# Attention scores: key columns streamed three times, the scaled maximum on GpSimd, and no fillers between VectorE's rank steps

## What was changed

Each score product now reads the batch's 38 key columns three times over (a broadcast, no copy in memory) and writes 114 columns, its own tile and the two to the right; the later tiles overwrite these copies, and those behind the last tile are not read. The scaled maximum moves from VectorE's queue to GpSimd's, where it stands between `mask_q(n + 2)` and `mask_p(n)`. The three memsets in the rank steps are gone.

```diff
                     for i, (at, half) in enumerate(parts):
-                        ins = mm(ps(s, tile * T, (tile + 1) * T), qm[:, s, at:at + P],
-                                 kT[:, half * B * T + n * T:half * B * T + (n + 1) * T],
+                        keys = kT[:, half * B * T + n * T:half * B * T + (n + 1) * T]
+                        ins = mm(ps(s, tile * T, (tile + 3) * T), qm[:, s, at:at + P],
+                                 keys.unsqueeze(1).broadcast_to([P, 3, T]),
                                  start=(i == 0), stop=(i == len(parts) - 1))
...
                 done(1)
-                v.tensor_scalar(nb[:, s], mx[:, s, :, 0], -0.25, None, ALU.mult).then_inc(nb_ready, 1)
...
                 done(2)
-                plain()
...
                 done(3)
-                plain()
...
                 done(4)
-                plain()
...
+            def shift(n):
+                s = n % 2
+                pool.wait_ge(top_step, 6 * n + 1)
+                if n >= 2:
+                    pool.wait_ge(exp_ready, n - 1)
+                g.tensor_scalar(nb[:, s], mx[:, s, :, 0], -0.25, None, ALU.mult).then_inc(nb_ready, 1)
+
             mask_q(0)
             mask_q(1)
+            shift(0)
             for n in range(B):
                 mask_q(n + 2)
+                if n + 1 < B:
+                    shift(n + 1)
                 mask_p(n)
```

## The program it belongs to

```python
q = (x @ Wq.T).reshape(B, S, H, D).transpose(0, 2, 1, 3)      # B 16, S 38, H 16, D 16
k, v = ...                                                     # likewise
scores = jnp.einsum('bhqd,bhkd->bhqk', q, k) / jnp.sqrt(D)
kth = jax.lax.top_k(scores, S // 2)[0][..., -1:]
keep = (scores >= kth) & (scores >= thr)
attn = jax.nn.softmax(jnp.where(keep, scores, -jnp.inf), axis=-1)
out = jnp.einsum('bhqk,bhkd->bhqd', attn, v)
return out.transpose(0, 2, 1, 3).reshape(B, S, H * D) @ Wo.T + bo
```

## Where the time went without the edit

| what | before |
|---|---|
| median of three runs | 547.81 us (546.43 to 549.57) |
| the profiled execution's own time | 546.24 us |
| its span in the trace | 544.4 us |
| busy: TensorE / VectorE / ScalarE / GpSimd | 466.3 / 325.6 / 132.7 / 175.1 us |
| granted TensorE clock, mean | 0.853 |
| score products (L801), matrix products | 192, mean 382 ns |

### One profiled run, no edit

How to read it: one execution, slowest core, us unless ns; L and a number is a source line. 1 busy time by engine, 2 the same in 40 slices (tenths; PEclk the granted TensorE clock), 3 DMA queues, 4 the chain that set the end, 5 groups by cost and what they waited for, 6 DMA issues and landing times. The chain is left out here.

```text
span 544.4 us, 7336 instructions
## 1 busy us (share of the span) xinstructions
PE 466.3 (86%) x2348; PEld 336.0 (62%) x2348; DVE 325.6 (60%) x1232; ACT 132.7 (24%) x356; POOL 175.1 (32%) x190
## 2 busy tenths in 40 slices
PE   3974688989989995799978988895798999999996
PEld 2753245546545564454764778884555678989884
DVE  0277899999999879764481599999241511000102
ACT  1124123113121223352202533333204011212110
POOL 0106466676788756200131233331020120000003
PEclk9978699999999997699997855555555899999999
DMA  8922740301213002900019300000000022999003
GB/s 250 391 84 41 204 141 1 116 2 60 76 57 83 1 19 76 388 17 0 0 50 372 121 10 10 9 10 9 3 0 0 11 82 63 316 310 341 27 19 100
DMA packets 46130, 52.70 MB, mean 97 GB/s; under 512 B 19175, under 2 KB 39505, under 8 KB 45100
## 3 DMA queue, kind: packets, MB, share of 16 engines
q1 hardware_dynamic: 44076, 49.61, 29.0%
q0 software_dynamic: 480, 1.31, 0.9%
q10 hardware_dynamic: 1536, 1.31, 0.8%
HBM read 44.42 MB, written 9.90 MB: 100 GB/s over the span
## 5 line engine op out<-in xcount | busy, mean ns | idle before, releaser
L527 PE MATMUL psum<-r 128*128 128x80 f32 (+2 forms) x432 | 69.7, 319 | 0.7 <-ACT r L1116 0.7
L1763 POOL TENSOR_TENSOR sr<-r 128x512 f32<-128x512 f32 x38 | 48.8, 1284 | 44.1 <-DVE r L1389 44.1
L527 PEld LDWEIGHTS psum<-r 128*128 128x128 f32 (+1 forms) x432 | 57.0, 183 | 7.9 <-ACT r L1116 1.1
L1660 DVE TENSOR_TENSOR r<-r,psum 128x320 f32<-128x320 f32 x16 | 7.8, 488 | 76.7 <-ACT r L1214 76.7
L650 PE MATMUL psum<-r,ident 128*128 128x512 f32 x76 | 43.1, 650 | 11.7 <-POOL r L1751 11.6
L654 PE MATMUL psum<-r,ident 128*128 128x512 f32 x76 | 42.5, 641 | 10.5 <-DVE r L1376 10.0
L665 PEld LDWEIGHTS psum<-sr,ident 128*128 128x128 f32 x320 | 40.1, 192 | 8.9 <-issue 7.4
L801 PE MATMUL psum<-r 128*128 128x38 f32 x192 | 39.4, 382 | 4.0 <-POOL r L1802 3.2
L665 PE MATMUL psum<-sr,ident 128*128 128x128 f32 (+1 forms) x320 | 42.1, 277 | 0.5 <-POOL sr L1763 0.5
L801 PEld LDWEIGHTS psum<-r 128*128 128x128 f32 x192 | 37.4, 296 | 6.5 <-POOL r L1802 5.1
L1751 POOL TENSOR_TENSOR r<-r 128x512 f32<-128x512 f32 x38 | 40.1, 1057 | 0.0
(11 more groups left out here) (242 smaller groups left out, 844.3 us busy)
## 6 DMA issues: line engine op xcount, KB each, us to landing
r<-in_gate_up SPq DMA_DIRECT2D x8, 1024.0 KB, 6.2
r<-in_down SPq DMA_DIRECT2D x12, 512.0 KB, 8.8
packed_dram<-r SPq DMA_DIRECT2D x4, 768.0 KB, 3.2
r<-packed_dram SPq DMA_DIRECT2D x3, 768.0 KB, 5.2
xs_dram<-in_zero SPq DMA_DIRECT2D x16, 128.0 KB, 2.6
w1t<-in_gate_up SPq DMA_DIRECT2D x2, 1024.0 KB, 7.2
sr<-in_down SPq DMA_DIRECT2D x4, 512.0 KB, 9.2
w2t<-in_gate_up SPq DMA_DIRECT2D x2, 1024.0 KB, 8.7
```

Source lines behind the costliest of these rows:

```text
L527: ins = mm(dst, lhs(k), rhs(k), start=(k == 0), stop=(k == chunks - 1))
L1763: g.tensor_tensor(dst, s4(state[t % 2]), along_i(tcol(t, PR)), ALU.mult).then_inc(sr_ready, 1)
```

## On the chip

New time over old: 0.992, so faster.

The changed kernel takes 542.0 us (median of 20 runs, 540.86 to 547.02) against 546.65 us for the kernel before (20 runs, 545.65 to 549.93). The ratio is 0.992, with a 95% interval of 0.9900 to 0.9941: faster by 4.65 us. The profiled execution took 541.39 us, its span is 539.5 us.

The account below looks back on a forecast made before the run. The prediction took VectorE to set the pace through the sixteen batches, between about 310 and 380 us. It took 547.8 us less 2 for VectorE's shorter queue, with no clock gain, and predicted 546.0 us, range 537 to 555.

Parts of the forecast that it names:

- VectorE's queue: Batches on VectorE: removing the scaled maximum saves about 0.12 us each, the memsets almost nothing; 16 x 0.12, roughly 2 us.
- GpSimd's scaled maximum: In the batches: comes some 0.3 us later, but later work has over a microsecond to spare, so nothing reaches the end.
- the division for each third batch: VectorE between about 310 and 380 us: adds about a microsecond and a half to rank steps recurring every 4.46 us.
- The clock put at nothing: Batches, about 310 to 380 us: full clock slightly likelier than not, but worth little since VectorE leads.
- the only gain that it allowed from one: Projections behind the attention: if the clock stays up into them, a better end near 538 us.
- The way to slower: Batches: clock stays at 0.50, TensorE becomes the pace, each batch 0.5 us longer, 8 us less 2, about 554 us.
- The stages behind: After the batches: TensorE idles 6.8 us before the last batches' turns; output projection probably starts at half clock anyway.

## Review

### Why the direction and the range held, and the size came out short

**Outcome.** The time fell by 0.8% (546.65 to 542.0 us), from two separate gains: VectorE's queue is shorter by 0.117 us per batch, 1.76 us in all, and TensorE's clock no longer falls behind the first two batches' score products, which brings VectorE's first mask 1.5 to 3.1 us sooner. The forecast was 1.8 us (547.8 to about 546), inside the range given (537 to 555) and on the right side, but under half of what came. The forecast held the first gain only; as the range is 18 us wide, that it held says little.

**VectorE's queue: as forecast.** The prediction priced the scaled maximum at 0.12 us per batch, since it overlaps its neighbours, and the memsets at almost nothing, about 2 us in all. From the first batch's mask to the last, the kernel before takes 72.35 us, the changed one 70.59: 1.76 us, or 0.117 per batch. With the keys read once as before and only VectorE's queue changed the stretch took 70.58 us; with the memsets alone taken out it took 72.20 us and the kernel 547.28 us against 546.89. So nearly all of this part, 1.62 us (72.20 less 70.58), is left for the scaled maximum, whose place between the first rank step and the first replacement went to GpSimd (0.23 us there, off the path). Two side readings were off without touching the sum. GpSimd's scaled maximum was to come 0.3 us later; against the start of the first rank step it starts 0.68 us behind it in place of 0.62 (371.86 less 371.18, and 371.86 less 371.24). And the division for each third batch, put at a microsecond and a half, lengthens its batch by 1.22 us (361.92 to 367.60 us in the chain of the kernel before, less 4.46): its instructions last 0.45 and 1.01 us, but overlap their neighbours.

**The clock put at nothing: the step that failed.** The prediction said that a higher clock in the batches is worth little because VectorE leads there, and its sum held no term for the clock; the only gain that it allowed from one lay in the projections behind the attention. In the later batches the clock did rise, which the prediction thought slightly likelier than not, from 0.50 to 0.71 over 340 to 380 us, and was worth nothing: with the keys tripled from the third batch on, it was 0.71 there too, and first to last mask took 70.56 us, as with none tripled (70.58). But the reasoning looked only at the steady stretch from 310 us. At the start of the pipeline TensorE does the first two batches' scores and then projects the values for all batches; ScalarE copies the five pieces of the values out, and only then batch 1's scores, for which VectorE waits. There TensorE is the pace. In the kernel before, the clock fell behind 24 back-to-back passes of 38 columns, and the projection ran at 0.72 on average (302 to 308.1 us) and took 6.25 us. With 114 columns it stayed at 1.00 (300.5 to 305.1 us) and took 4.71 us, so that the first mask came 8.16 us after the first score product and not 9.63. With the keys tripled in the first two batches only, these were 4.71 and 8.16 us again.

The Trainium skill, page "TensorE: Matmul & The Clock Gate", Part 1, puts it that "the default state is throttled, and activity releases the throttle". The traces bear this out only in part: TensorE's records show it busy all the time in either kernel (2.85 of 2.85 us over the passes of 38 columns, 2.75 of 2.75 over those of 114), and yet the clock fell behind the former (0.72 over the projection) and stayed at 1.00 behind the latter. That the added columns hold the clock is shown, in three traces with them and four without; why they do is not.

**What the keys are worth, 1.5 to 3.1 us.** In two kernels with 38 columns in the first two batches the first mask came 9.6 us after the first score product (9.63 and 9.62), in two others 11.28 us (score passes 3.59 and 3.52 us, projection 7.21 and 7.29); in all three with 114 columns there it was 8.01 to 8.16. Which of the two comes differs between executions whose program is the same up to there. So the keys gave 1.5 us between the kernel before and the changed one (9.63 less 8.16), and 3.1 us against the traces with 11.28. The latter are the like ones: there, as in the changed kernel, the 32 passes right ahead of the scores took 10.3 us (10.27 and 10.34; 10.29 in the changed kernel), and 11.1 to 11.2 in the two with 9.6. The same page says in that part that one kernel can spend a different number of products at the slow clock from run to run; the two kinds agree with it: one projection of the values, with 38 columns ahead of it, took 6.25 us in two traces and 7.21 and 7.29 in two others.

**The sum.** 1.76 and 1.5 to 3.1 us make 3.3 to 4.9 us; the medians moved by 4.65, and the interval of the ratio allows 3.2 to 5.5. How often either kind comes in the runs without a trace is not known, so how the 4.65 divides between the two parts stays open by about a microsecond and a half. In the two profiled executions the spans differ by 4.9 us, but 1.4 of that (299.15 less 297.75) arose ahead of the first changed instruction, 0.9 of it in the 32 passes just named (11.18 and 10.29 us), and is not credited to the change. By time alone the parts are 0.27% (with the keys tripled and nothing else, 545.63 us against 546.4; the interval reaches zero) and 0.49% (with only VectorE's queue changed, 543.9 us), together near the whole 0.8%.

**The way to slower: priced wrong.** As its strongest way to a slower kernel the prediction had TensorE become the pace at half clock, with 0.09 us more for each of a batch's twelve score passes, worked out between rows of 38 and of 256 columns (0.24 and 0.52 us make it 0.10). Twelve passes of 38 columns take 2.78 us at half clock (with the keys tripled in the first two batches only, at 341.7 us); twelve of 114 take 2.91 us (changed kernel, 365.18 us). That is 0.01 us per pass: between 38 and 114 columns the added ones come almost free, and a line drawn to 256 columns does not hold there. So the added columns bring 0.13 us per batch at half clock, not 1.1, which is too little to make TensorE the pace: it was idle for 8.4 of 40 us there in the kernel before. Nor do the 0.5 us per batch that this way needed follow from its own price: 79% of the mean batch of 4.82 us (72.35 over fifteen) and 1.1 us more make 4.9.

**The stages behind: as forecast.** The prediction said that TensorE would idle ahead of the last batches' turns and start the output projection at half clock. In the changed kernel it idles 6.96 us there (6.80 before), the output projection starts at half clock (2.07 us for four passes, as before), and from the last mask to the end it takes 163.3 us before and 163.0 after.

### What to carry to other kernels

Price a higher clock where TensorE is waited for, and look at the start of a pipeline apart from its steady part: here two batches of sixteen held all that the streamed copies gave. Where short products lead into a longer TensorE stage that somebody waits for, streaming the columns again is worth a trial: here it kept the clock up for 0.01 us per pass. On a queue that sets the pace, an instruction is worth the distance that it adds between its neighbours (0.12 us here), not its recorded duration (0.20), and the three memsets that overlap their neighbours were worth 0.01 us per batch. Before crediting a gain to a pair of traces, compare what stands ahead of the change in both: here the passes ahead of it (10.3 or 11.2 us) told which traces are alike.

### What was not expected of the hardware

Tripling the columns of a score product cost 0.01 us per pass at half clock (2.91 us for 2.78 over twelve). Products of 38 columns with no gap in TensorE's records (2.85 of 2.85 us busy, granted 1.00) were followed by a fall of the clock inside a projection with 256 columns per pass. And the same program up to the first score product took from 297.51 to 302.81 us, more than the change itself is worth.
